# Routed expert tiles: w1 as the stationary operand, and weights loaded per tile

### Which function is being tuned?

```python
probs = jax.nn.softmax(x @ gate_w.T, axis=-1)
topv, topi = jax.lax.top_k(probs, 4)
topv = topv / jnp.sum(topv, axis=-1, keepdims=True)
W = jnp.zeros((T, E)).at[jnp.arange(T)[:, None], topi].set(topv)
h = jax.nn.silu(jnp.einsum('th,eih->tei', x, w1))        # x: 512x512, w1, w2: 16x512x512
routed = jnp.einsum('tei,ehi,te->th', h, w2, W)
```

### What does the change do?

w1 becomes the stationary operand and the tokens the moving one, in 16 blocks of 128x128 by 128 columns, so the product comes out with the hidden index on the partitions. Silu writes it to `ht`, from which the second product reads; the transposes of the hidden values and their copy are gone. The weights are loaded for every tile, to place j mod 4, with the expert's number read when the load is issued; the loads begin once the table is written and the shared expert's up-product is done, and a load waits for the store of the tile four back.

```diff
-                def load_expert(e):
-                    for n, w in enumerate((w1T, w2T)):
-                        eng.dma_start(ring[:, e % RINGW, n, :].rearrange("p (k n) -> p k n", n=D), rows(w[e, :, :]))\
-                           .then_inc(s_expert[e % RINGW], 16)
-
-                eng.wait_ge(pe_out, OUT_Q)
-                load_expert(0)
+
+                eng.wait_ge(dve_table, 2)
                 eng.wait_ge(pool_bl, NS)
-                load_expert(1)
-                eng.wait_ge(pe_out, OUT_G)
-                load_expert(2)
                 eng.wait_ge(pe_out, OUT_U)
-                load_expert(3)
-                eng.wait_ge(dve_table, 2)
-                for e in range(RINGW, NEXP):
-                    done = eng.value_load(table[0:1, TILES + e - RINGW:TILES + e - RINGW + 1], min_val=1, max_val=TILES)
-                    eng.wait_ge(pe_y, done)
-                    load_expert(e)
-                for j in range(TILES):
+
+                def pass_on(j):
                     eng.wait_ge(s_y[j % 2], 16 * (j // 2 + 1))
                     eng.sem_inc(tile_stored, 1)
+
+                for j in range(TILES):
+                    if j >= RINGW:
+                        pass_on(j - RINGW)
+                    number = eng.value_load(table[0:1, j:j + 1], min_val=1, max_val=NEXP)
+                    if j == RINGW - 1:
+                        eng.wait_ge(pe_out, OUT_D)
+                    wait(eng, pe_y, j - RINGW + 1)
+                    for n, w in enumerate((w1T, w2T)):
+                        eng.dma_start(ring[:, j % RINGW, n, :].rearrange("p (k n) -> p k n", n=D),
+                                      w[bass.ds(number + (-1), 1), :, :].rearrange("e (k p) n -> p (e k) n", p=P))\
+                           .then_inc(s_weights[j % RINGW], 16)
+                for j in range(TILES - RINGW, TILES):
+                    pass_on(j)
...
                 def silu(j):
                     eng.wait_ge(pe_h, j + 1)
-                    wait(eng, pe_ht, j - 1)
-                    eng.activation(hs[:, j % 2, :], psum[:, HBANK[j % 2], :], ACT.Silu).then_inc(act_h, 1)
-
-                def take_hidden(j):
-                    eng.wait_ge(pe_ht, j + 1)
                     wait(eng, pe_y, j - 1)
-                    eng.activation(ht[:, j % 2, :, :].rearrange("p k n -> p (k n)"), psum[:, HTBANK[j % 2], :],
-                                   ACT.Copy).then_inc(act_ht, 1)
+                    eng.activation(ht[:, j % 2, :, :].rearrange("p k n -> p (k n)"), psum[:, HBANK[j % 2], :],
+                                   ACT.Silu).then_inc(act_h, 1)
...
-                def first(j, at):
+                def weights_of(j):
+                    eng.wait_ge(s_weights[j % RINGW], 32 * (j // RINGW + 1))
+                    return ring[:, j % RINGW, 0, :], ring[:, j % RINGW, 1, :]
+
+                def first(j, w1):
                     eng.wait_ge(act_xt, j + 1)
                     wait(eng, act_h, j - 1)
-                    for k in range(KT):
-                        ins = eng.matmul(psum[:, HBANK[j % 2], :], xt[:, j % AHEADX, k, :],
-                                         weights_ring[:, bass.ds(at + k * D, D)], start=(k == 0), stop=(k == KT - 1))
+
+                    for m in range(KT):
+                        for k in range(KT):
+                            ins = eng.matmul(psum[:, HBANK[j % 2], m * P:(m + 1) * P],
+                                             w1[:, k * D + m * P:k * D + (m + 1) * P], xt[:, j % AHEADX, k, :],
+                                             start=(k == 0), stop=(k == KT - 1))
                     ins.then_inc(pe_h, 1)
```

More of the change, by code:

```diff
@@ L1178, in perceiver_program @@
             spare = sb3("spare", [P, 2, KT * D])
-            hs = sb3("hs", [P, 2, D])
             ht = sb3("ht", [P, 2, KT, P])
@@ L1205, in perceiver_program @@
             s_sent = sem("s_sent")
-            s_expert = [sem(f"s_expert{n}") for n in range(RINGW)]
-            expert_here = sem("expert_here")
+            s_weights = [sem(f"s_weights{n}") for n in range(RINGW)]
             s_xg = [sem(f"s_xg{n}") for n in range(AHEADX)]
@@ L1212, in perceiver_program @@
             act_h = sem("act_h")
-            pe_ht = sem("pe_ht")
-            act_ht = sem("act_ht")
             pe_y = sem("pe_y")
@@ L1233, in perceiver_program @@
             last_use = (OUT_A, OUT_KV, OUT_Q, OUT_G, OUT_U, OUT_D)
-            HBANK, YBANK, HTBANK, XTBANK = (0, 5), (1, 2), (3, 4), (6, 7)
+            HBANK, YBANK, XTBANK = (0, 5), (1, 2), (6, 7)
             UBANK = (4, 5, 6, 0)
@@ L1322, in _ @@
                                            bounds_check=TILES * P - 1, oob_is_err=False).then_inc(s_sent, 16)
-                for e in range(NEXP):
-                    eng.wait_ge(s_expert[e % RINGW], 32 * (e // RINGW + 1))
-                    eng.sem_inc(expert_here, 1)
+                eng.wait_ge(dve_table, 2)
                 for n in range(TOPK):
@@ L1413, in _ @@
                 load_tokens(AHEADX + 2)
-                take_hidden(0)
                 for j in range(TILES):
@@ L1418, in _ @@
                     take_output(j)
-                    if j + 1 < TILES:
-                        take_hidden(j + 1)
                     store_output(j)
@@ L1494, in transpose_tokens, with second @@
                     ins.then_inc(pe_xt, 1)
[L1496 to L1500, removed]
-                    for k in range(KT):
[L1502 to L1510, removed]
-                def first(j, at):
+                def weights_of(j):
+                    eng.wait_ge(s_weights[j % RINGW], 32 * (j // RINGW + 1))
+                    return ring[:, j % RINGW, 0, :], ring[:, j % RINGW, 1, :]
+                def first(j, w1):
                     eng.wait_ge(act_xt, j + 1)
                     wait(eng, act_h, j - 1)
-                    for k in range(KT):
-                        ins = eng.matmul(psum[:, HBANK[j % 2], :], xt[:, j % AHEADX, k, :],
-                                         weights_ring[:, bass.ds(at + k * D, D)], start=(k == 0), stop=(k == KT - 1))
+                    for m in range(KT):
[3 more added lines that the diff above has]
+                                             start=(k == 0), stop=(k == KT - 1))
                     ins.then_inc(pe_h, 1)
-                def second(j, at):
+                def second(j, w2):
                     if j < 2:
                         eng.wait_ge(dve_x3, YBANK[j] - SHARED + 1)
-                    eng.wait_ge(act_ht, j + 1)
+                    eng.wait_ge(act_h, j + 1)
                     wait(eng, act_y, j - 1)
@@ L1526, in second @@
                         ins = eng.matmul(psum[:, YBANK[j % 2], :], ht[:, j % 2, k, :],
-                                         weights_ring[:, bass.ds(at + (KT + k) * D, D)], start=(k == 0),
+                                         w2[:, k * D:(k + 1) * D], start=(k == 0),
                                          stop=(k == KT - 1))
                     ins.then_inc(pe_y, 1)
-                weights_ring = ring[:, :, :, :].rearrange("p r w n -> p (r w n)")
                 eng.wait_ge(dve_table, 2)
@@ L1534, in _ @@
                 transpose_tokens(1)
-                at = expert_of(0)
-                first(0, at)
+                w1, w2 = weights_of(0)
+                first(0, w1)
                 transpose_tokens(2)
-                transpose_hidden(0)
                 for j in range(TILES):
                     if j + 1 < TILES:
-                        at_next = expert_of(j + 1)
-                        first(j + 1, at_next)
-                    second(j, at)
+                        next1, next2 = weights_of(j + 1)
+                        first(j + 1, next1)
+                    second(j, w2)
                     if j + 1 < TILES:
-                        transpose_hidden(j + 1)
-                        at = at_next
+                        w2 = next2
                     if j + AHEADX < TILES:
```

### Where does the old version spend its time?

One profiled execution on the slowest core, in us unless ns is written; L12 is line 12 of the kernel. 1 busy time (PEld: TensorE's weight loads), 2 busy tenths in 40 slices (PEclk: granted clock), 3 DMA queues, 4 the chain that ended last, 5 costly groups with the idle time before them and its releaser, 6 DMA issues. The chain is left out here.

```text
span 1699.1 us, 24557 instructions
## 1 busy us (share of the span) xinstructions
PE 1649.5 (97%) x8005; PEld 986.1 (58%) x8005; DVE 953.3 (56%) x1422; ACT 716.3 (42%) x817; POOL 869.1 (51%) x394
## 2 busy tenths in 40 slices
PE   8999999999999999999999999999988799999998
PEld 6788888876454554555545555555434577445443
DVE  4534444447777777777777777777788645000010
ACT  4221112222565556555655655555663321222222
POOL 3020000022988889888988898889896333000030
PEclk9999999999999999999999999999999899999999
DMA  7475566565237333324232423332900335557742
GB/s 266 154 244 203 187 203 207 185 185 163 67 99 269 91 92 85 96 71 109 67 96 76 109 62 96 88 97 62 320 26 0 125 124 198 173 180 254 272 150 74
DMA packets 126138, 238.88 MB, mean 141 GB/s; under 512 B 11056, under 2 KB 43824, under 8 KB 118272
## 3 DMA queue, kind: packets, MB, share of 16 engines
q1 hardware_dynamic: 63248, 159.78, 31.8%
q10 hardware_dynamic: 59904, 68.69, 11.6%
q0 software_dynamic: 2928, 9.64, 1.7%
HBM read 152.08 MB, written 85.98 MB: 140 GB/s over the span
## 5 line engine op out<-in xcount | busy, mean ns | idle before, releaser
L824 POOL TENSOR_TENSOR pool_sum<-pool_sum,prob 128x1024 f32<-128x1024 f32 x304 | 729.3, 2399 | 59.0 <-ACT prob L860 34.4
L1017 DVE TENSOR_REDUCE mx<-psum 128x1 f32<-128x512 f32 x968 | 606.3, 684 | 187.1 <-PE psum L916 185.4
L860 ACT ACTIVATE prob<-psum 128x1024 f32<-128x1024 f32 x512 | 505.4, 1023 | 344.9 <-PE psum L945 332.0
L916 PE MATMUL psum<-ks,qmax 96*128 96x512 f32 x968 | 372.2, 430 | 0.3
L928 PE MATMUL psum<-prob,vh 128*32 128x512 f32 x2048 | 336.1, 600 | 0.1
L928 PE MATMUL psum<-prob,ones 128*32 128x512 f32 x704 | 333.3, 599 | 0.0
L945 PE MATMUL psum<-qexp,ks 98*128 98x512 f32 x1024 | 325.0, 400 | 8.4 <-ACT prob L860 8.4
L916 PEld LDWEIGHTS psum<-ks,qmax 96*128 96x128 f32 x968 | 181.4, 187 | 204.7 <-issue 120.9
L945 PEld LDWEIGHTS psum<-qexp,ks 98*128 98x128 f32 x1024 | 185.2, 189 | 52.8 <-ACT prob L860 19.1
L928 PEld LDWEIGHTS psum<-prob,vh 128*32 128x32 f32 x2048 | 75.8, 109 | 176.1 <-issue 123.2
L471 POOL TENSOR_TENSOR AL<-q_raw,AH 128x2048 fp32r<-128x2048 f32 x1 | 4.6, 4607 | 255.5 <-ACT AH L534 255.5
(11 more groups left out here) (210 smaller groups left out, 1628.8 us busy)
## 6 DMA issues: line engine op xcount, KB each, us to landing
ks<-kh_scratch SPq DMA_DIRECT2D x120, 256.0 KB, 4.0
kh_scratch<-khi ACTq DMA_DIRECT2D x16, 1024.0 KB, 4.3
kl_scratch<-klo ACTq DMA_DIRECT2D x16, 1024.0 KB, 6.3
v_scratch<-vsb ACTq DMA_DIRECT2D x16, 1024.0 KB, 5.1
vh<-v_scratch SPq DMA_DIRECT2D x16, 1024.0 KB, 4.9
ring<-w1T_dram SPq DMA_DIRECT2D x16, 1024.0 KB, 6.2
ring<-w2T_dram SPq DMA_DIRECT2D x16, 1024.0 KB, 9.9
craw<-ctxT_dram SPq DMA_DIRECT2D x15, 1024.0 KB, 5.5
```

The lines of the kernel that those rows point to most:

```text
L824: eng.tensor_tensor(pool_sum[u][:, :, :], so_far, pair, ALU.add).then_inc(pool_added, 1)
L860: eng.activation(prob[:, at:at + 2, :], psum[:, 2 * b:2 * b + 2, :], ACT.Exp)\
L916: ins = eng.matmul(psum[:, bank, :], qmax[n][0:3 * E, qt * P:(qt + 1) * P], ks[n][0:3 * E, kc * CH:(kc + 1) * CH], start=True, stop=True)
L1017: ins = eng.tensor_reduce(mx[:, qt, kc:kc + 1], psum[:, RING[at[2]], :], AX.X, ALU.max)
```

### How fast was the old version?

| | us |
|---|---|
| median of three runs | 1700.53 (1699.28 to 1701.59) |
| the profiled execution's own time | 1700.81 |
| its span in the profile | 1699.1 |
| first routed product starts (in the span) | 1448.69 |
| last routed product ends | 1691.80 |
| ScalarE's wait for the first product, 31 times in all | 85.4 |
| TensorE busy, share of the span | 97% |
| TensorE's granted clock, mean share of full speed | 0.988 |

### What did the forecast say?

It took the DMA engines as the bound, 7.55 us a tile against TensorE's 7.35: the end as before if never idle, some 13 us later at 95% busy. It expected about 8 us more, 1708 us, 8 in 10 between 1692 and 1728.

### Faster or slower?

Change in run time: +1.7%.

The kernel after the change takes 1730.01 us (median of 4 runs, 1726.61 to 1730.39), the kernel before 1701.06 us beside it. The ratio is 1.0166, with a 95% interval of 1.0148 to 1.0184: slower by 29 us, clear of the noise.

The account below looks back on a forecast made before the run.

Parts of the forecast that it names:

- the DMA engines becoming the bound: In the routed stretch, DMA work of 7.55 us a tile would exceed TensorE's 7.35 us.
- little slack: A load starts only when the store four tiles back has landed; a pair's two loads took 10 us before.
- TensorE's gain of 14 us: Routed stretch: a tile falls from 7.74 to about 7.35 us, 0.39 us over 30 tiles, plus some 2 us at the ends.
- the pace read from the transposes: First product: a weight load plus 128 columns takes 0.11 us, as in a transpose, so 32 take about 3.5 us.
- DMA work of 7.55 us a tile: Routed tiles on all 16 engines: 6.1 us for 2.10 MB of weights and 1.5 us for tokens and results.
- about 95% busy: DMA engines from about 1428 us: at 95% busy the end comes some 13 us later than when never idle.
- 1428 + 255 us: DMA work from about 1428 us: scatter, 31 tiles and gathers, 255 us when never idle; last weights land near 1681 us.
- The rival named: Routed stretch: transfers overlap better than their shares say, TensorE stays the bound, 1687 us; faster was given 0.22.

### Why was the prediction wrong?

The main cause: SyncE issues a tile's weights only when the store of the tile four back has landed, and that wait closes a loop of 25.9 us for three tiles (the three-tile turns in the chain of waits took 24.4 to 26.8 us), longer than the three tiles' 22.3 us of work on TensorE (3 x 7.45). With that one wait taken away and every byte still moved, the kernel took 1703.6 us instead of 1730.0, so 26 of the 29 us are its price.

- **The direction was right, the size was not.** Forecast were 1708 us, with 1692 to 1728 as the range; measured were 1730. The direction rested first on the DMA engines becoming the bound, and that did not happen: with the store's wait gone TensorE was never idle from 1491 to 1608 us. The kernel was slower through the wait that the forecast had named beside this and called "little slack", so part of it was luck.
- **TensorE's gain of 14 us: right in kind, somewhat too large.** The forecast took the first product at 3.5 us and the tile at 7.35. It took 3.57 and 7.45, so the tile gains 0.29 us instead of 0.39, and over 30 tiles 9 us instead of 12. With the weights loaded only once the kernel took 1691.1 us, 10 us below before. A load and 128 columns did keep the pace read from the transposes: 32 pairs in 3.57 us are 0.11 us each.
- **DMA work of 7.55 us a tile: nearly right.** With the store's wait gone the DMA share was 1.00 while tiles came every 7.45 us, so a tile costs some 7.45 us of it. Wrong was to read this as a pace that the engines cannot beat: shares up to 1.05, at some 390 to 400 GB/s, were read in other stretches, and in this one the second load of a pair landed 4.4 us before the product that needs it.
- **The step that failed: that the DMA engines would be about 95% busy, and a tile take about 7.9 us.** The forecast named the wait for the store and then priced it only as "little slack", as lost percent of a busy engine; no row gave the 95%. Its own sum put the end 13 us later at 95%, and the forecast took about 8 of them without a working (its 1428 + 255 us also make 1683 and not 1681). The wait had to be summed as a loop. The place of tile j-1 goes to tile j+3, but the store of j-1 stands behind the second product of j-1, which TensorE issues after the first product of j. So the loop is load (10.6 us from its first issue to its landing), first product 3.84, second 3.45, eviction 0.6, store 6.5 and about 0.9 of issuing and small gaps, over three tiles and not four. From 1494.72 to 1603.58 us, 13 tiles took 8.37 us each, with a DMA share of 0.90. What was missing was not room on the engines but a load allowed to start: with the wait taken off, the share rose to 1.00 and the tiles to TensorE's pace.
- **The store's own time was left out.** Its median was 3.8 us before and 5.7 after, 6.5 us in the loop shown. It need not have been a surprise: the 3.8 us before is a median over stores of 2 us apart from the weight loads and of about 7 us among them, and with weights for every tile the 2 us kind is gone from the middle (from 1490 to 1670 us the stores, in groups of two or three, have medians of 5.5 to 6.2).
- **The start was left out.** The forecast counted the scatter as DMA work to be done some time, but the scatter and the first load of tokens are on TensorE's path. Beside the weights they took 13.9 us instead of 6.5, and the first product started 7.3 us later. With the loads of tiles 1 to 3 held back until the scatter had landed, on top of the store's wait taken off, the kernel took 1699.0 us instead of 1703.6. In the two profiled executions the first product then started 32.6 instead of 36.5 us behind the end of the sorting, against 29.5 in the kernel before.
- **The rival named, that transfers overlap and TensorE stays the bound at 1687 us,** came true in its first half once the store's wait was gone. The kernel still took 1703.6 us: in the profiled execution the later start and one late load (3.8 us of waiting, and a first product of 5.46 us behind it) are what set it apart from the kernel with the weights loaded only once.

The account from the ends of the last product in the profiled executions: before 1691.8 us, after 1721.3. With the new product and the weights loaded only once it ends at 1681.1, so 40.2 us were added. The first product starts 6.3 us later than there (1455.9 against 1449.6); TensorE waits 25.7 us for weights; two first products after the longest waits (7.6 and 4.2 us) ran at a lower granted clock (0.54 and 0.70), at 6.79 and 5.35 us instead of 3.84, which is 4.5 us; and each of the 13 restarts costs about 0.27 us (3.84 against 3.57), 3.5 us together. That makes 40.0. The loads per tile with the old product took 1731.6 us, as long as the whole change: there the transposes and the longer tile were hidden in the waiting.

### What carries over to other kernels?

When a load is made to wait for something new, write out the loop that it closes, in the order in which each engine issues its work, and count how many tiles one turn really advances; a ring of four places may be worth three. Let a load wait for the last reader of its place and for nothing else, and do other bookkeeping of the same queue afterwards. When transfers are multiplied, price the small ones that share the engines as well, where they stand on the path: here they lengthened beside the large ones. A median over a mixed stretch hides that price; read it from the transfers that ran beside the large ones.

### What did the runs show of the hardware?

While weights, scatter and tokens overlapped, after the change, the DMA engines moved 400 GB/s:

```profile
1441.00:1456.00 15.00, 6.07 (x27) 4.68 (x26) 0.69 (x1) 0.60 (x1) 0.68 (x1) 0.76 1.05 400
```

In the even part with the store's wait gone they moved 352 GB/s at a share of 1.00, as much as the tiles asked for. The Trainium skill, "DMA: Bandwidth & Descriptors", section Bandwidth, says that for transfers between HBM and SBUF the HBM's limit of about 358 GB/s per core binds, and that this is what each core gets when both cores of the HBM's domain stream. The 400 GB/s of these 15 us, in a kernel on one core, are above it; the 352 GB/s are below it and no test of it.

Small transfers of one queue lengthened beside a busy other queue: a 256 KB store took 2.1 us (median) with the weights loaded only once and 5.7 with the weights per tile, though ScalarE issues it and SyncE the weights. The same page, section Issuing engines are not separate DMA queues, says that transfers of all engines run on the same 16 DMA engines and interleave; the trace agrees, with those two numbers.

TensorE's clock fell after a wait. It had waited 7.58 us for weights before the first product at 1657.46 us, and the granted clock in the 10 us around that start was 0.57 of full speed, near the lower of its two levels (1.2 of 2.4 GHz); in this kernel the waits of 2.8 us and less were followed by products of 3.84 us:

```profile
1655.00:1665.00 10.00, 7.54 (x35) 7.06 (x36) 3.68 (x6) 0.60 (x1) 4.21 (x4) 0.57 1.05 391
```

The length of the wait alone did not decide it. With the loads per tile and the old product, a wait of 2.84 us was followed by a first product of 6.70 us at a granted clock of 0.55, and one of 3.71 us by 3.70 us at 1.00. What decided it beside the length, these runs leave open.
